# Asking for the next pair of x tiles at the head of SyncE's turn

## The diff under test

The wait for `xT_lo` and the load of x_in move, unchanged, from near the end of SyncE's turn to its beginning, ahead of the waits and the transposes of q and k. They are still done in the same turns and wait for the same count.

```diff
         def step(tiles):
             t1, t2, t3, _, t5 = tiles
+            if t1 and t1.parity == 0 and (t1.loop is not None or t1.b < NT - 2):
+
+                sp.wait_ge(s["xT_lo"], t1.count(2))
+                sp.dma_start(x_in[:, :, :], x_cols_pairs[t1.pair() + 1]).then_inc(x_loaded, 16)
             if t1:
 
                 hold(sp, s["qk_again"], t1.count(), "sp_passed")
...
                 sp.dma_start(x1_tiles[t5.number()], x1_rows[:, t5.parity, :]).then_inc(x1_stored[t5.parity], 16)
-            if t1 and t1.parity == 0 and (t1.loop is not None or t1.b < NT - 2):
-
-                sp.wait_ge(s["xT_lo"], t1.count(2))
-                sp.dma_start(x_in[:, :, :], x_cols_pairs[t1.pair() + 1]).then_inc(x_loaded, 16)
             if t3 and t3.parity == 0:
```

## The computation

```python
x = x + linear_attention_layernorm(causal_attention(x, cond))        # first stage
x = x + fp4_ffn(lstm(x, cond2))                                      # second stage

def causal_attention(x, image, ...):                # 16 heads of 16
    q, k, v = split(x @ c_attn_w + c_attn_b)
    k, v = concat([image @ uk_w.T + uk_b, k]), concat([image @ uv_w.T + uv_b, v])
    attn = softmax(where(causal, q @ k.T / 4, -10000) + mask)
    return (attn @ v) @ c_proj_w + c_proj_b

def linear_attention_layernorm(y, ...):
    q, k, v = relu(y @ Wq.T + bq), relu(y @ Wk.T + bk), y @ Wv.T + bv
    out = (q @ (k.T @ v)) / max(q @ k.sum(), 1e-6) + y
    return (out - mean) / sqrt(var + 1e-5) * gamma + beta
```

## Where the time went without the edit

| | value |
|---|---|
| median of 3 runs | 1034.89 us (1028.22 to 1036.23) |
| the profiled execution's own time | 1030.74 us |
| its span | 1029.0 us |
| TensorE busy | 813.0 us (79%) |
| VectorE busy | 743.6 us (72%) |
| ScalarE busy | 419.0 us (41%) |
| GpSimd busy | 367.0 us (36%) |
| loads of x_in | 16, 256 KB each, 2.9 us from issue to landing |
| transposes of q and k | 64, 4.2 us from issue to landing |

### One profiled run, no edit

The page is one execution under the profiler, slowest core; times in us unless marked ns, Lnnn a source line. Parts: engine busy times, 40 slices in busy tenths (PEclk is TensorE's granted clock), DMA queues, the critical chain, the costliest instruction groups (busy, mean ns, idle before and its releaser), DMA issues.

```text
span 1029.0 us, 22961 instructions
## 1 busy us (share of the span) xinstructions
PE 813.0 (79%) x7750; PEld 509.1 (49%) x7750; DVE 743.6 (72%) x1836; ACT 419.0 (41%) x1081; POOL 367.0 (36%) x500
## 2 busy tenths in 40 slices
PE   3337657787887777677866899999999999999984
PEld 1124434454554544454544555666566656665642
DVE  5276778667667666667855488888888888888884
ACT  2144435354445554454533333333343333433431
POOL 0044666665566655565752011111111111111111
PEclk9657888789898988998978999999999999999998
DMA  6944445555565555655641000000000000000001
GB/s 121 225 88 94 102 96 93 114 115 117 119 124 108 119 114 120 123 113 118 129 83 33 5 11 22 17 17 21 22 21 22 21 21 17 16 22 21 22 22 26
DMA packets 192752, 72.28 MB, mean 70 GB/s; under 512 B 163633, under 2 KB 191665, under 8 KB 192692
## 3 DMA queue, kind: packets, MB, share of 16 engines
q1 hardware_dynamic: 192692, 71.45, 33.1%
HBM read 25.19 MB, written 8.47 MB: 33 GB/s over the span
## 4 chain that ended last, share of the span: by engine, by line
PE 30%; DVE 9%; issue 6%; ACT 4%; POOL 1%; DVEq 0%; DMA 0%; POOLq 0%; ACTq 0%; SPq 0%
PE bank L906 7%; PE bank L895 6%; PE bank L990 6%; PE bank L758 5%; DVE hqT L1520 3%; PE bank L982 3%; ACT hqT L1191 2%; DVE h_value L170 1%; PE bank L886 1%; DVE bank L164 1%; ACT sig L1156 1%; DVE ffn_room L1486 0%; DVE bank L166 0%; DVE fc L1454 0%; DVE h L1470 0%
## 5 line engine op out<-in xcount | busy, mean ns | idle before, releaser
L710 POOL TENSOR_TENSOR ffn_room<-h_value,h_scale 128x704 f32<-128x704 f32 x32 | 44.3, 1386 | 292.3 <-DVE h_value L171 292.3
L758 PE MATMUL bank<-gu,xqT 128*128 128x512 f16 (+1 forms) x576 | 129.2, 364 | 1.0 <-DVE xqT L1535 1.0
L906 PE MATMUL bank<-wh,h 128*64 128x512 f16 x768 | 100.2, 385 | 3.5 <-ACT h L1166 2.1
L895 PE MATMUL bank<-wx,x1T 128*64 128x512 f16 x768 | 95.3, 384 | 3.8 <-DMA x1T<-x_split 3.8
L895 PEld LDWEIGHTS bank<-wx,x1T 128*64 128x64 f16 x768 | 78.8, 202 | 15.8 <-DMA x1T<-x_split 4.3
L990 PE MATMUL bank<-dn,hqT 128*128 128x256 f16 x576 | 70.2, 277 | 20.4 <-DVE hqT L1520 20.4
L636 POOL TENSOR_TENSOR prob<-prob,row_max 128x520 f32<-128x520 f32 x64 | 68.7, 1073 | 47.9 <-DVE row_max L1337 47.6
L758 PEld LDWEIGHTS bank<-gu,xqT 128*128 128x128 f16 x576 | 54.0, 98 | 53.8 <-issue 10.6
L1156 ACT ACTIVATE sig<-bank 128x256 f32<-128x256 f32 x64 | 24.7, 386 | 130.1 <-PE bank L906 126.7
L643 POOL TENSOR_TENSOR p<-prob,p 128x512 f16<-128x512 f32 x64 | 71.7, 1120 | 10.2 <-ACT p L1074 9.3
L990 PEld LDWEIGHTS bank<-dn,hqT 128*128 128x128 f16 x576 | 54.7, 99 | 34.8 <-DVE hqT L1520 28.1
(11 more groups left out here) (193 smaller groups left out, 1909.9 us busy)
## 6 DMA issues: line engine op xcount, KB each, us to landing
vimg_in<-image_values SPq DMA_DIRECT2D x32, 136.0 KB, 3.1
x_in<-in_x_columns SPq DMA_DIRECT2D x16, 256.0 KB, 2.9
x_res<-in_x SPq DMA_DIRECT2D x16, 256.0 KB, 3.0
x_rows<-x_rows_sb SPq DMA_DIRECT2D x32, 128.0 KB, 1.9
ffn_room<-x_rows SPq DMA_DIRECT2D x64, 64.0 KB, 2.2
out<-ffn_room SPq DMA_DIRECT2D x64, 64.0 KB, 2.0
add_mask<-in_mask_Bx1x1xS_ff SPq DMA_DIRECT2D x2, 512.0 KB, 7.2
qkT<-qk SPq DMA_TRANSPOSE x64, 4.2
```

Of the source, the lines that this page charges most:

```text
L710: pool.tensor_tensor(blocks(hq, FF), blocks(fp4_h.value, FF), spread(fp4_h.scale, FF), ALU.mult).then_inc(s["hq_ready"], 1)
L758: last = pe.matmul(dst, lhs(a, c), rhs(b, c), start=first and c == 0 and a == b, stop=c == C - 1 and (a, b) == parts3[-1], skip_group_chec ...
L895: last = pe.matmul(bank[e][B * h:B * h + B, :], x1T16[m][:, c, :, at], half_cols(wx16, a, c, h), start=False, stop=True, skip_group_check= ...
L906: last = pe.matmul(bank[e][B * h:B * h + B, :], h16[:, m, c, :], half_cols(wh16, a, c, h), start=False, stop=True, skip_group_check=True)
```

## Expected

No engine is full in the first stage; a loop of waits sets the turn. Fifteen times 3.26 us is 49 us, less 2 us for load packets and other waits; from 1034.9 that leaves 988 us, between 973 and 1004.

## On the chip

New time over old: 0.961, so faster.

| | before | after |
|---|---|---|
| median | 1033.36 us | 991.00 us (990.58 to 996.84) |
| the profiled execution's own time | 1030.74 us | 991.4 us |
| its span | 1029.0 us | 989.6 us |
| TensorE busy | 813.0 us (79%) | 809.4 us (82%) |
| VectorE busy | 743.6 us (72%) | 759.8 us (77%) |

The ratio is 0.961, with a 95% interval from 0.955 to 0.966. The kernel before was run once more beside the changed one, which makes its median 1033.36 us, so the change took away 42.4 us.

What follows compares the result with a forecast made beforehand.

Steps and rivals of the forecast that it cites:

- Not all of the wait comes back: At ScalarE's copy of q and k, first stage: of the 5.0 us wait, only 3.26 us are the load's alone.
- The request delays nothing at the head: SyncE's turn head: the 0.40 us request fits in the 2.0 us before the transposes start, so it delays nothing.
- 15 times 3.26 us less 2 us: First-stage loop: 15 waits give back 3.26 us each, 49 us, less 2 us for packets beside transposes and other waits.

## Looking back

### Why the prediction was right

The forecast was 988 us with a range of 973 to 1004 us; the kernel took 991.0 us, 42.4 us less than before.

**The main cause.** ScalarE takes its work in the order of its program. Ahead of the copy of q and k it casts the next tile's x, and in 15 of the turns that cast stood still, 5.0 us each in the mean, for a load that SyncE had asked for late: in the steady part of the pipeline (tiles 10 to 30) only 2.7 to 3.0 us before the cast ran. The transposes, the scores and the next turn's products come behind that copy. Asking at the head of the turn gives the load 10.2 to 11.3 us instead, the wait at the cast fell from 79.4 us to 4.5 us, and the kernel took 42.4 us less. Four variants of the kernel, with the kernel before and the changed one, show that it is the lateness:

| where the request stands | the cast waits for x_in, in all | time |
|---|---|---|
| one transfer later than before | 93.1 us | 1045.3 us |
| as before | 79.4 us | 1033.9 us |
| two transfers earlier | 54.0 us | 1012.5 us |
| at the head of the turn (the change) | 4.5 us | 991.0 us |
| at the head, and a second load at the old place | 3.8 us | 989.0 us |
| no loads after the first | 5.3 us | 989.7 us |

The Trainium skill, page "DMA: Bandwidth & Descriptors", section "Rules for kernel authors", advises to issue a DMA early, compute, and wait on its semaphore late. The runs agree, with the numbers of this table: the load took 2.6 to 2.9 us to land in either place, and only its reader's wait changed.

The forecast named ScalarE alone, but the late cast held VectorE as well, which makes the low part of x from it before the low part of q and k. VectorE waited 60.8 us for that cast in 15 waits, and not at all after the change. So the late load held two engines at once. That the load's lateness was the cost is shown; how much of it went by ScalarE's copy alone is not, as no run put the copy ahead of the cast.

**Not all of the wait comes back: right.** The forecast said that of the 5.0 us only the part after the products of q and k are done is the load's alone. Over the whole kernel, ScalarE's wait for those products rose from 29.4 to 62.2 us as the other fell by 74.9 us; some of the rise comes from slower products, told below. The table shows it too: the first 25.4 us of wait taken away, from the old place to two transfers earlier, gave 21.3 us, or 0.84 us for each us of wait; the last 49.5 us, from there to the head, gave 21.5 us, or 0.43 us for each.

**The request delays nothing at the head: right.** In the turn of the changed kernel that was read, SyncE is done with the request at 382.00 us, 1.2 us ahead of the data that the transposes of q and k wait for. A kernel without these loads took 989.7 us, 1.3 us less than with them and within the spread.

**The size, 15 times 3.26 us less 2 us, together 47 us: near the measured 42.4 us, wrong in how it is spread.** The 3.26 us, by which the copy ran behind its products, came from a single turn, and the 15 loads are not alike. What follows is from the two profiled executions, whose spans are 39.4 us apart. In the twenty turns of the steady part, ten loads gave 35.0 us, 3.5 us each. In the ten turns ahead of them, five loads gave 6.5 us, 1.3 us each. Of the rest, 1.1 us were lost up to the first copy of q and k (it starts at 31.5 us against 30.4 us) and 1.4 us in the last turn, and the second stage took 0.4 us less: 35.0 + 6.5 - 1.1 - 1.4 + 0.4 is 39.4 us.

For the five early loads the term was 2.0 us each too large, because it gave those turns the size of a steady one. By the forecast's own measure they had little to give. In four of the five, of the kernel before, the copy ran only 2.92, 0.90, 0.04 and 2.62 us behind its products; the third of these:

```profile
153.15 0.42 SPq L574 DMA_DIRECT2D x_in<-in_x_columns  x1
...
154.23 2.77 PE L758 MATMUL bank<-attn,xT 128*128 128x512 f16 x6
...
155.82 0.41 ACT L1057 CAST xT<-x_in 128x256 f16<-128x256 f32 x1 [1.39 <-DMA x_in<-in_x_columns]
...
157.04 0.58 ACT L1090 CAST qk<-bank 128x512 f16<-128x512 f32 x1 [0.82 <-PE bank L758]
```

The cast waits for its load here, and the copy still starts as its products end (154.23 plus 2.77 is 157.00). In the very first of the five the copy ran 13.31 us behind its products, and it still ran 7.90 us behind them after the change; the two turns around it took 38.5 us before and 38.2 us after. The early turns are also longer (17.6 us each before and 16.9 us after, against 14.5 and 12.8 us later on), and they carry the conversion of weights for the second stage. That this conversion is what holds them was read from the code and their length, and was not tried.

For the ten steady loads the term was a little too small, and that it came so close is in part luck, as two things offset each other. The copy ran 3.1 to 5.1 us behind its products there, 4.2 us in the mean, so the one turn that was read was on the low side. And not all of that came back: the ten turns that had held a late load fell from 16.65 to 12.55 us in the mean, 4.1 us each, but the ten turns between them rose from 12.43 to 13.02 us, 0.6 us each, where more of the products of q and k ran slowly.

**The same flaw in a variant.** With the request two transfers earlier, 32 us had been expected, as 15 times 2.14 us, and 21.3 us were measured. There, too, the steady turns gave more for each load, 1.7 us, than the early ones, 1.1 us.

### What to carry to other kernels

Where a load's reader stands early in the turn of an in-order engine, count the time from the request to the reader, not the load's length: if it is under the time to landing, ask earlier in the issuing engine's order, as soon as the buffer's last reader is done, as long as the request's own wait ends before the next thing that engine must send. Then read how long after its *other* input the stalled engine's next instruction ran; that, and not the idle time, bounds what comes back (here 4.2 us in a steady turn, of which 3.5 us came). Take that size from several turns, of the start of the pipeline as well as of its steady part.

### What the runs showed of the hardware that was not expected

With the turns shorter, more of the products of q and k ran at the lower of TensorE's clock levels, though the mean granted clock rose. The group of these products, before and after, from the two pages (busy us, mean ns of one):

```profile
L758 PE MATMUL bank<-attn,xT 128*128 128x512 f16 x192 | 64.1, 485 | 0.0
```

```profile
L758 PE MATMUL bank<-attn,xT 128*128 128x512 f16 x192 | 73.9, 545 | 0.0
```

Six such products took 2.77 us where the granted clock was 0.50, the level of 1.2 GHz, and 1.46 us where it was 1.00, the level of 2.4 GHz. Two stretches of the kernel before, in the view of windows, with the granted clock third from the end:

```profile
390.51:393.28 2.77, 2.77 (x9) 1.12 (x8) 1.09 (x3) 0.19 (x1) 1.76 (x3) 0.50 0.52 143
361.11:362.57 1.46, 1.46 (x10) 0.74 (x9) 0.97 (x3) 0.35 (x1) 0.30 (x2) 1.00 0.31 88
```

All six were fast in 14 of the twenty steady turns of the kernel before and in 8 of those of the changed kernel. They stand in the loop, and over the kernel the group's busy time rose by 9.8 us, while the mean granted clock of the twenty steady turns rose from 0.88 to 0.92. The turns without a late load show the price: of these, in both kernels together, the 13 with fast products took 12.0 to 12.4 us, and the 7 with some or all of them slow took 13.0 to 13.8 us, 1.2 us more in the mean. Of the ten such turns in each kernel, one was slow before and six after. Five more at 1.2 us are 6 us, an estimate, and the ten turns together rose by 5.9 us. This fits the 3.5 us that each load of the steady part gave, although the copy had run 4.2 us behind its products; no run held the clock to show it by experiment. The Trainium skill, page "TensorE: Matmul & The Clock Gate", section "Part 1: The HAM clock gate", says that throttled is the default and that activity releases it. The mean clock agrees: the same twenty turns had 0.92 when they were done in 255.8 us, 0.90 at 274.1 us and 0.88 when they took 290.8 us. For the single instructions on the loop the mean is no guide.
